# Expert rows scaled where they are made, and gathers that add into the residual rows

**Profiler page.** One profiled execution on the slowest core, in us unless ns is written; L12 is line 12 of the kernel. 1 busy time (PEld: TensorE's weight loads), 2 busy tenths in 40 slices (PEclk: granted clock), 3 DMA queues, 4 the chain that ended last, 5 costly groups with the idle time before them and its releaser, 6 DMA issues. The chain is left out here.

```text
span 1210.6 us, 21285 instructions
## 1 busy us (share of the span) xinstructions
PE 1007.9 (83%) x6656; PEld 739.8 (61%) x6656; DVE 752.5 (62%) x1864; ACT 391.2 (32%) x945; POOL 471.5 (39%) x576
## 2 busy tenths in 40 slices
PE   0167888888999993787898998998779999599998
PEld 0155777486777772455575565565459998466665
DVE  7984666555322223676777787777705775487784
ACT  0142333212222224233444344344214453222221
POOL 4982000147000003432333333221026776378885
PEclk9978999957999997887989999998789999799999
DMA  9902600033121111652553653652140000000000
GB/s 315 344 28 99 250 0 0 1 110 136 62 61 60 59 55 34 123 115 66 115 119 71 117 127 69 112 118 61 58 157 23 0 0 0 1 1 18 17 17 18
DMA packets 66816, 94.91 MB, mean 78 GB/s; under 512 B 9272, under 2 KB 58888, under 8 KB 65328
## 3 DMA queue, kind: packets, MB, share of 16 engines
q1 hardware_dynamic: 63536, 85.48, 26.8%
q0 software_dynamic: 3200, 8.43, 2.1%
HBM read 53.28 MB, written 40.34 MB: 77 GB/s over the span
## 5 line engine op out<-in xcount | busy, mean ns | idle before, releaser
L1505 PE MATMUL ex_ps<-we_raw,ex_xT 128*128 x320 | 117.8, 492 | 0.0
L2274 DVE TENSOR_REDUCE fa_nm<-fa_ps 128x2 f32<-128x514 f32 x128 | 83.5, 690 | 34.7 <-PE fa_ps L2520 34.0
L2064 ACT ACTIVATE fa_eT<-fa_ps 128x512 f32<-128x512 f32 x128 | 72.9, 591 | 64.2 <-PE fa_ps L2579 62.4
L3364 PE MATMUL qf_ps<-qf_wg,qf_xT 128*128 128x352 f32 x272 | 91.9, 484 | 1.4 <-ACT qf_xT L3157 1.4
L451 PE MATMUL tk_ps<-tk_u,tk_qb 64*32 64x64 f32 x1024 | 23.8, 267 | 69.0 <-POOLq L318 57.0
L1419 DVE COPY ex_hT<-ex_ps 128x384 f32<-128x384 f32 x40 | 22.3, 558 | 92.5 <-PE ex_ps L1514 92.4
L2579 PE MATMUL fa_ps<-fa_qs,fa_ks 128*128 128x256 f32 x256 | 64.4, 347 | 13.4 <-ACT fa_eT L2064 11.4
L2520 PE MATMUL fa_ps<-fa_ks,fa_qs 126*128 126x258 f32 x256 | 64.1, 357 | 12.5 <-DVE fa_nm L2274 7.8
L3364 PEld LDWEIGHTS qf_ps<-qf_wg,qf_xT 128*128 128x128 f32 x272 | 51.4, 198 | 31.1 <-issue 8.4
L1505 PEld LDWEIGHTS ex_ps<-we_raw,ex_xT 128*128 128x128 f32 x320 | 55.6, 193 | 22.3 <-issue 1.4
L2947 PE MATMUL ff_ps<-ff_xT,wg_f 128*128 128x128 f32 x544 | 66.1, 282 | 3.2 <-ACT ff_xT L2846 3.2
(11 more groups left out here) (506 smaller groups left out, 2376.9 us busy)
## 6 DMA issues: line engine op xcount, KB each, us to landing
x_rows<-tk_zero SPq DMA_DIRECT2D x8, 2176.0 KB, 17.6
we_raw<-in_L_ffn_W SPq DMA_DIRECT2D x24, 384.0 KB, 7.8
fa_qs<-fa_qk_rows SPq DMA_DIRECT2D x14, 514.0 KB, 8.7
fa_ks<-fa_qk_rows SPq DMA_DIRECT2D x28, 257.0 KB, 10.8
ex_xin<-x_rows SPq DMA_DIRECT2D x40, 128.0 KB, 2.0
y_rows<-ex_y SPq DMA_DIRECT2D x40, 128.0 KB, 1.7
fa_rsb<-fa_rs_rows SPq DMA_DIRECT2D x32, 132.0 KB, 2.8
fa_qk_rows<-fa_qhl SPq DMA_DIRECT2D x32, 128.5 KB
```

Of the source, the lines that this page charges most:

```text
L1505: last = mm(ps[:, bank + t % 2, 0:HD], xT[:, t % 2, k, :], raw[:, ds(e, 1), m, k * HD:(k + 1) * HD], start=(k == 0), stop=(k == KC - 1))
L2064: cp(eT[:, j % 8, :], ps[:, ST + j % 2, :], ACT.Exp).then_inc(z["e_ready"], 1)
L2274: nc.vector.tensor_reduce(nm[:, :, j], ps[:, b:b + 2, 0:TOK], AX.X, ALU.max, negate=True).then_inc(z["max_done"], 1)
L3364: last = mm(ps[:, GB + 2 * g + a, 0:HALF], xT[:, k, :], wg[:, g, k, a * HALF:(a + 1) * HALF], start=(k == 0), stop=(k == KC - 1))
```

**Old kernel.**

- time of the timed runs: 1211.39 us
- span of the profiled execution: 1210.6 us
- PE busy over the span: 1007.9 us, 83%
- DVE busy: 752.5 us, 62%
- ACT busy: 391.2 us, 32%
- POOL busy: 471.5 us, 39%
- expert tiles, 286 to 464 us (178.0 us): PE 176.99, DVE 51.68, ACT 45.56 us busy, granted clock 1.00
- entry to the second attention, 464 to 510 us (46.0 us): PE 19.97, DVE 24.71, ACT 16.97, POOL 25.35 us busy, clock 0.77
- its loop, 600 to 690 us (90.0 us): PE 81.19, DVE 68.07, ACT 38.32, POOL 29.87 us busy, clock 0.96

**Task.**

```python
# 8 batches x 257 tokens, C = 256, 8 experts, top 2, hidden size 384
gate_logits = xf @ Wr
w, idx = jax.lax.top_k(gate_logits, TOP_K)
w = jax.nn.softmax(w, axis=-1)
comb = jnp.sum(w[:, :, None] * jax.nn.one_hot(idx, NUM_EXPERTS, dtype=w.dtype), axis=1)
h = jnp.einsum('nc,ech->neh', xf, W1)
g = jnp.einsum('nc,ech->neh', xf, W3)
y = jnp.einsum('neh,ehc->nec', jax.nn.silu(h) * g, W2)
out = jnp.einsum('nec,ne->nc', y, comb)
...
h = h + _L0_ffn_ref(_layernorm(h, axis=-1), ...)
h = h + _L1_attn_ref(_layernorm(h, axis=-1), ...)
```

**Patch.** The router's weights are put beside each expert's gate weights on the host, rolled so that the expert's own column comes first. The gate projection of a tile therefore also gives the 8 logits of its rows, own expert first. VectorE takes the two largest and forms 2*own - first - second, ScalarE takes the tanh of half of it, and VectorE makes 0.5 + 0.5*tanh, the row's share; ScalarE scales the result row by it as it copies it out of PSUM. The steps that computed the shares of all tokens, and ScalarE's Exp for them, are gone. In the second attention the gathers add straight into h, by an indirect DMA with an add. Two adds to one tile follow each other, so the second waits for the first. The multiply-adds on VectorE, the index copies on GpSimd and the gather buffer are gone.

```diff
@@ expert stage, ScalarE
-            cp(wt[:, :, :], wt[:, :, :], ACT.Exp).then_inc(z["ex_ready"], 1)
...
-                cp(y[:, t % 3, :], ps[:, YB, 0:SEQ], ACT.Copy).then_inc(z["y_ready"], 1)
+                act.wait_ge(z["share_ready"], t + 1)
+                cp(y[:, t % 3, :], ps[:, YB, 0:SEQ], ACT.Copy, scale=share[:, t % 2:t % 2 + 1]).then_inc(z["y_ready"], 1)
+
+            def halves(t):
+                act.wait_ge(z["lead_ready"], t + 1)
+                if t >= 2:
+                    act.wait_ge(z["share_ready"], t - 1)
+                cp(half[:, t % 2:t % 2 + 1], lead[:, t % 2:t % 2 + 1], ACT.Tanh, scale=0.5).then_inc(z["half_ready"], 1)
...
                 if t >= 1:
+                    halves(t - 1)
                     result(t - 1)
+            halves(NT - 1)
             result(NT - 1)
@@ expert stage, VectorE (differences, weights and shares of all tokens are removed)
+            def leading(t):
+                q = t % 2
+                own.unit(t)
+                dve.wait_ge(z["sl_ready"], t + 1)
+                own(nc.vector.max(out=best[:, q, :], in_=ps[:, GB + q, HD:HD + NE]))
+                own.wait()
+                if t >= 2:
+                    dve.wait_ge(z["half_ready"], t - 1)
+                own(stt(lead[:, q:q + 1], ps[:, GB + q, HD:HD + 1], 2.0, best[:, q, 0:1], ALU.mult, ALU.subtract))
+                own.wait()
+                tt(lead[:, q:q + 1], lead[:, q:q + 1], best[:, q, 1:2], ALU.subtract).then_inc(z["lead_ready"], 1)
+                own.end()
+
+            def shares(t):
+                q = t % 2
+                dve.wait_ge(z["half_ready"], t + 1)
+                if t >= 2:
+                    dve.wait_ge(z["y_ready"], t - 1)
+                ts(share[:, q:q + 1], half[:, q:q + 1], 0.5, 0.5, ALU.mult, ALU.add).then_inc(z["share_ready"], 1)
+
             for t in range(NT):
                 if t >= 1:
                     turned(t - 1)
+                    shares(t - 1)
                 hidden(t)
+                leading(t)
@@ expert stage, TensorE
-                    last = mm(ps[:, bank + t % 2, 0:HD], xT[:, t % 2, k, :],
-                              raw[:, ds(e, 1), m, k * HD:(k + 1) * HD], start=(k == 0), stop=(k == KC - 1))
+                    n, lo = ((HD + NE, 0), (HD, UP_AT))[m]
+                    last = mm(ps[:, bank + t % 2, 0:n], xT[:, t % 2, k, :],
+                              raw[:, ds(e, 1), lo + k * n:lo + (k + 1) * n], start=(k == 0), stop=(k == KC - 1))
...
+                    pe.wait_ge(z["lead_ready"], t - 1)
                 up(t, 0, owners[t])
@@ second attention, GpSimd
-            def routed_rows(u):
-                if not isinstance(u, int) or u:
-                    pool.wait_ge(z["mixed"], u + 1)
-                g.tensor_copy(at[:, :, :], pos_i[:, :, ds(2 * u, 2)]).then_inc(z["at_ready"], 1)
-                pool.wait_ge(z["at_ready"], u + 1)
-                pool.sem_inc(z["pool_go"], 1)
-                for t in range(2):
-                    for a in range(2):
-                        gather(got[:, t, a, :], at[:, a, t:t + 1], "got_in")
+            def gather(tile, rows, choice, done):
+                g.indirect_dma_start(out=h[0:rows, tile, :], out_offset=None, in_=y_rows[:, :],
+                                     in_offset=bass.IndirectOffsetOnAxis(ap=pos_i[0:rows, choice, tile:tile + 1], axis=0),
+                                     compute_op=ALU.add).then_inc(z[done], 16)
+
+            def first_rows(u):
+                for t in range(2):
+                    gather(2 * u + t, P, 0, "got_one")
+
+            def second_rows(u):
+                pool.wait_ge(z["got_one"], 32 * (u + 1))
+                for t in range(2):
+                    gather(2 * u + t, P, 1, "got_two")
...
-            for a in range(2):
-                gather(xn[0:BATCH, a, :], pos_i[0:BATCH, a, CLS:TILES], "got_c")
-            routed_rows(0)
+            gather(CLS, BATCH, 0, "got_c")
+            first_rows(0)
+            step(g.memset(mem["mhalf"][:, 0:2], -0.5))
+            pool.wait_ge(z["got_c"], 16)
+            gather(CLS, BATCH, 1, "got_c")
+            second_rows(0)
             step(g.tensor_scalar(w["bqk"][:, 0:KC], w["bqk"][:, 0:KC], 0.25, None, ALU.mult))
             step(g.tensor_scalar(w["bq2"][:, 0:1], w["bq2"][:, 0:1], 0.125, None, ALU.mult))
             pool.sem_inc(z["w_ready"], 1)
+            pool.wait_ge(z["mixed"], 1)
+            reciprocal_deviation(nc, pool, mem, s, (slice(CLS, TILES),))
+            shift(nc, pool, mem, s, (slice(CLS, TILES),))
+            pool.sem_inc(z["normc_ready"], 1)
+            deviations(0)
+            first_rows(1)
             step(g.memset(dm[:, :, :], 1.0))
...
-            deviations(0)
-            routed_rows(1)
+            second_rows(1)
+            first_rows(2)
@@ its loop, GpSimd
+                if three:
+                    first_rows(u + 3)
                 share_weights(u, 1)
                 if two:
                     deviations(u + 2)
                 if three:
-                    routed_rows(u + 3)
+                    second_rows(u + 3)
@@ its loop, VectorE (mix(u, 0) and mix(u, 1) were the multiply-adds, 2 and 3 the statistics)
-                    if sl == 1 and two:
-                        mix(u + 2, 0)
                     if sl == 1 and more:
                         high_queries(u + 1, 1 - p)
-                    if sl == 1 and two:
-                        mix(u + 2, 1)
-                    if sl == 1 and more:
                         high_keys(u + 1)
-                    if sl in (5, 6) and two:
-                        mix(u + 2, sl - 3)
+                    if sl == 5 and two:
+                        row_sums(u + 2)
+                    if sl == 6 and two:
+                        row_means(u + 2)
@@ host
+         "L0_ffn_W1": np.concatenate([a["L0_ffn_W1"], np.stack([np.roll(a["L0_ffn_Wr"], -e, axis=1) for e in range(NE)])],
+                                     axis=2),
```

More of the change, by code:

```diff
@@ L1019 @@
 NJ = HD // P
+UP_AT = 2 * (HD + NE)
+DOWN_AT = UP_AT + 2 * HD
+EXPERT = DOWN_AT + NJ * SEQ
 NT = (2 * BATCH * TOK + NE * (P - 1)) // P
@@ L1043, in routed_experts @@
     lr = sb("ex_lr", [P, TILES, NE + 6])
-    wt = sb("ex_wt", [P, TILES, NE])
-    tot = sb("ex_tot", [P, TILES])
+    best = sb("ex_best", [P, 2, 8])
+    lead = sb("ex_lead", [P, 2])
+    half = sb("ex_half", [P, 2])
+    share = sb("ex_share", [P, 2])
     valid = sb("ex_valid", [P, TILES])
@@ L1071, in routed_experts @@
     place = sb("ex_place", [P, TILES, NE])
-    hit = sb("ex_hit", [P, TILES, NE])
     pos = sb("ex_pos", [P, 2, TILES])
@@ L1079, in routed_experts @@
     pos2 = sb("ex_pos2", [P, 2, TILES])
-    pos_i, share = mem["pos_i"], mem["share"]
+    pos_i = mem["pos_i"]
     xin = sb("ex_xin", [P, XBUFS, SEQ])
@@ L1093, in routed_experts @@
     x_rows, y_rows = d["x_rows"], d["y_rows"]
-    names = ("norm_ready", "pst", "vst", "fetched", "xn_ready", "x_ps", "xs_ready", "lg_ps", "const_ready", "d_ready",
-             "ex_ready", "sel_ready", "rank_ps", "rank_read", "placed", "owned", "scattered", "scattered_first", "xt_ps", "xt_ready", "g_ps", "u_ps",
-             "sl_ready", "hid_ready", "ht_ps", "ht_ready", "y_ps", "y_ready", "stored", "part_ready", "added", "done")
+    names = ("norm_ready", "pst", "vst", "fetched", "xn_ready", "x_ps", "xs_ready", "lg_ps", "const_ready", "sel_ready", "rank_ps", "rank_read", "placed", "owned", "scattered", "scattered_first", "xt_ps", "xt_ready", "g_ps", "u_ps",
+             "sl_ready", "hid_ready", "ht_ps", "ht_ready", "y_ps", "y_ready", "stored", "part_ready", "added", "done",
+             "lead_ready", "half_ready", "share_ready", "lead_step")
     z = {n: sem("ex_" + n, n in ("scattered", "scattered_first")) for n in names}
@@ L1179, in _ @@
                    ACT.Copy).then_inc(z["xs_ready"], 1)
-            act.wait_ge(z["d_ready"], 1)
-            cp(wt[:, :, :], wt[:, :, :], ACT.Exp).then_inc(z["ex_ready"], 1)
             def turned(t):
@@ L1334, in other_rows @@
                 dve.sem_inc(z["owned"], 1)
[L1336 to L1339, removed]
             def packing():
@@ L1365, in positions @@
                 s(ts(pos_i[:, :, :], pos2[:, :, :], -1.0, 0.0, ALU.add, ALU.max))
[L1367 to L1384, removed]
             for u in range(4):
@@ L1403, in _ @@
             choose(4)
-            differences()
             place_rows(4)
@@ L1420, in turned @@
                                       ).then_inc(z["ht_ready"], 1)
+            own = Steps(dve, z["lead_step"], 2)
+            def leading(t):
[16 more added lines that the diff above has]
+                ts(share[:, q:q + 1], half[:, q:q + 1], 0.5, 0.5, ALU.mult, ALU.add).then_inc(z["share_ready"], 1)
             for t in range(NT):
@@ L1433, in _ @@
                     positions()
[L1434 to L1439, removed]
             turned(NT - 1)
+            shares(NT - 1)
             s.wait()
@@ L1522, in down @@
```

(72 more changed lines are left out.)

**Effect.** The edit cost 0.77% of the run time.

The changed kernel took 1220.15 us (median of 12 runs, 1214.57 to 1229.09) and the kernel before, run beside it, 1209.33 us (12 runs). The ratio is 1.0077, 95% interval 1.0056 to 1.0099: slower by 9.3 us (0.0077 of 1209.33 us; the two medians lie 10.8 us apart). 1206 us was forecast, with a range to 1213. The profiled execution spans 1217.6 us, 7.0 us more than the one of before.

What follows compares the result with a forecast made beforehand. It took TensorE to have no gap in the expert stage and to wait for VectorE in the attention loop. 1211.4 + 1.2 (gate) - 1.5 (entry) - 5 (loop) = 1206.1, forecast 1206 us, 8 in 10 between 1199 and 1213.

Steps and rivals of the forecast that it cites:

- The gate projection of 392 columns: Expert stage: growing from 384 to 392 columns costs TensorE 1.2 us, all of it on the path.
- The small steps per tile: Expert stage: max, subtractions, tanh and share hide while VectorE and ScalarE wait for TensorE; Tanh adds no table load.
- I count 1.5 us gained there: Entry to second attention: dropped mixing and index copies outweigh serial gathers and six gathers instead of four; 1.5 us gained.
- I take 0.8 us for each of the six, 5 us: Attention loop: six bodies lose 2.6 us of VectorE mixing each, of which 0.8 us each comes back, 5 us.
- The wait that I took for a sign of VectorE's load: Attention loop: TensorE waits 10.8 us, seven times, for VectorE's sparse values, which stand behind the mixing in VectorE's order.
- The way to slower that I named: Late serial landings hold the entry 5 us and the loop 3, plus wider gate projection: 1219 us; slower overall 0.17.

Runs made afterwards that it cites:

- The expert half alone: Shares made and applied in the expert tiles, second attention as in the kernel before but adding without a share; 1211.38 us beside 1212.7 us, ratio 0.9986.
- a second order: Changed kernel with batch 0's low parts first, and batch 1's statistics moved behind the eighth head maximum; 1220.2 us beside 1210.07 us, ratio 1.0087.
- the attention half alone: Expert stage of the kernel before, shares computed but not applied, second attention's gathers adding into h; 1216.49 us beside 1212.7 us, ratio 1.0033.

**Why the prediction was wrong.**

The main cause: an indirect gather that adds holds GpSimd for 1.56 us (median of 34) where a plain one takes 0.95 us, and GpSimd's program is on the path at the entry to the second attention. With the add alone taken out, order and waits unchanged, the kernel took 1213.01 us where the kernel before took 1212.7 us beside it, ratio 1.0006; with the add taken out and a useless 0.6 us step on GpSimd behind each gather, it took 1221.9 us beside 1210.07 us, ratio 1.0088. (Both leave out the residual and the first expert's row, which the second gather overwrites.) The change itself had 1.0077 (1220.15 us beside 1209.33 us). Against the kernel without the add the change is 7.1 us late at GpSimd's first low parts, counted from the start of the second attention, and still 7.0 us late four loop bodies on: the loss is made at the entry. So the longer time on GpSimd is enough for a loss of this size, and neither the landing nor the packets are needed for it, though both grew (the landing 3.9 against 2.8 us with plain gathers in the same order, medians; the packets 6272 against 3200). The Trainium skill, "DMA: Bandwidth & Descriptors", section "SWDGE vs HWDGE vs iDMA", says that a DMA issued from GpSimd has its descriptors computed by a GpSimd core in software, and that adding is possible on this path only. The trace agrees: all 34 adding gathers are instructions of GpSimd. That one of them holds it longer is measured here; how the additional 0.6 us arises no run here shows.

Point by point:

- The gate projection of 392 columns was to cost 1.2 us of TensorE. This was right: TensorE's busy time in the expert tiles rose from 176.99 to 178.32 us. The expert half alone had the ratio 0.9986 (0.9962 to 1.001).
- The small steps per tile were to hide and Tanh was to need no table of its own. Right: there is one table load of 1283 ns in the stage, VectorE and ScalarE do 19 and 7 us more work, and TensorE has no new wait. The Trainium skill, "ScalarE activation tables: per-element evaluation and per-set limits", section "What a function is on this engine", says that two functions in different sets are one table load apart and two in one set need no switch; by that rule Silu and Tanh, which run in turn behind the single load, stand in one set.
- "I count 1.5 us gained there", at the entry, was the step that failed, in sign and size: from the stage start to the first head scores the kernel took 48.9 us where it had taken 41.4 us, 7.5 us lost. I counted six gathers ahead of GpSimd's low parts of the first strips instead of four, and gave the adding form no price of its own. Twelve adding gathers stand there (ten plain ones before), and each holds GpSimd 0.6 us longer, 12 x 0.6 = 7.2 us. The low parts stood 31.0 us after the stage start where they had stood at 24.1 us, and at 23.9 us with the same twelve gathers without the add, so the two additional gathers cost no more than the mixing and the copies that were dropped. At the price of plain gathers the 1.5 us were there at first: with the add taken out the rows of batch 0 started 13.8 us after the stage start against 15.4 us before, but of these 1.6 us only 0.3 us were left at the head scores (41.1 against 41.4 us). In these two traces 1.8 of the 7.5 us are TensorE's clock: behind an idle time of 7.67 us (2.98 us before) the product of the scaled output weights ran at a granted clock of 0.52 (nearly all at the level of 1.2 GHz) in place of 1.00 (2.4 GHz) and took 3.78 us in place of 1.99 us. (Behind waits of about 3 us it took up to 3.47 us in other kernels, so this part varies.)
- "I take 0.8 us for each of the six, 5 us", the gain in the loop, failed too: nothing of it came. VectorE lost the work (68.07 to 63.19 us in 90 us), but TensorE's wait for the sparse values that VectorE makes stayed 10.8 us, seven times, and its busy time in 90 us rose by 0.1 us only. A loop body was 44.4 us with the mixing and 44.4 us without it. The wait that I took for a sign of VectorE's load is set by TensorE itself: just before it VectorE was idle, 1.15 to 3.90 us, until TensorE's head scores came, and then took their maxima for 1.29 us. The kernel with plain gathers has both gains that I counted and not the price of the add; by my sum it would have had the ratio 0.9956 (1.2 - 1.5 - 5 = -5.3 us of 1211.4), and it had 1.0006 (0.998 to 1.0031).
- The way to slower that I named, 1219 us by late landings, came near the time with another mechanism, so its nearness is luck. (Its terms, 5, 3 and 1.2 us on 1211.4 us with no other gain, also add up to 1220.6 us and not to 1219.) Plain gathers with the same serial waits gave 1.0006, so the serial landings cost no more than the mixing that went away. The adding gathers did land later, by 1.1 us at the median (3.9 against 2.8 us) and not by several; only where gathers were moved beside the strips' transfers did one take 11.1 us, and 11.4 us in a second order. With GpSimd held as long and the landing at 2.8 us the loss was there.

Two things stay open. A better order was not found: with batch 0's low parts ahead of four gathers of batches 1 and 2 the head scores came 4.9 and 6.2 us earlier after the stage start, and the kernels took 1223.44 and 1220.2 us, ratios 1.0086 and 1.0087. In both GpSimd reached batch 1's low parts about as late as in the change (67.9 and 66.3 us against 67.3 us, where it was 61.8 us), but it had stood idle for 7.05 and 7.60 us on the way, waiting for VectorE, and the rows of batch 1 started later (52.8 and 54.5 us against 48.9 us). How much of this is GpSimd's held time, and how much the late landing and the new place of the statistics, no run separates. And the attention half alone, with 1.0033 (1.0006 to 1.0061), lost less than the whole change, though its trace shows the head scores and batch 1's low parts as late (49.9 and 67.0 us).

**What to carry to other kernels.**

Before an add is moved from VectorE into a gather, compare how long one adding gather holds GpSimd with what VectorE is freed of, and ask which of the two engines the next stage waits for. Here VectorE was freed of 21.6 us, which ended no wait of TensorE in the loop any earlier, and GpSimd was given some 20 us (34 x 0.6 us) more, with a third of them (12 gathers) in a stretch where TensorE waits for it. Work taken from an engine counts only if a wait of the bottleneck ends earlier: a wait of the same length in each body, as the 10.8 us here, has to be followed to what sets it before it is booked as a gain: if the engine that is waited for was idle just before, freeing it of work doesn't end the wait. And a longer wait of TensorE can cost more than its length: the product behind it ran at half the clock here (3.78 against 1.99 us).

**What the runs showed of the hardware.**

- An indirect gather of 128 rows of 1 KB that adds into SBUF held GpSimd for 1.56 us (median) against 0.95 to 0.97 us for the plain one, and landed after 3.9 us (median, all 34 gathers) against 2.8 us in the same order without the add. 32 of these and two small ones raised the queue's packets from 3200 to 6272 at the same 8.43 MB.
- A small GpSimd fill right behind a gather took 0.70 us with adding gathers (128x2, at 473.73 us, begun before the gather's own record had ended at 474.31 us) and 0.12 us with plain ones.
- An adding gather issued beside the strips' transfers took 11.1 us to land, where the median of that kernel's gathers is 3.9 us; in a second order one took 11.4 us.
- Behind 6.89 to 7.67 us without work TensorE's product of the scaled output weights took 3.78 us in three kernels, at a granted clock of 0.50 to 0.52; behind 2.69 to 3.66 us it took 1.99 to 3.47 us in five, at 0.58 to 1.00.
- ScalarE's copy of 128x256 out of PSUM took 473 ns with a scale from SBUF and 384 ns without.
